# Narrow column groups for the small matmuls in two gaps, and half of the expert sum on ScalarE and GpSimd

### Which function is being tuned?

```python
# layer 0: x = x + rnn(ln_c(x));  t = t + moe(ln_t(t))
def step(h, xg):                       # 1024 steps, 512 wide, 32 images
    h_new = jnp.tanh(xg + h @ w_hh.T)
...
router_probs = _softmax(x @ router_w + router_b)
top_p, top_i = jax.lax.top_k(router_probs, 2)
expert_out = jnp.einsum('bnd,edc->bnec', x, expert_w) + expert_b      # 8 experts
# layer 1: x = x + relu(conv_row(row + previous output row));  then t + ffn(ln_t(t))
Wx = jnp.einsum('bti,hi->bth', x, W)   # batch norm over all of it
def step(yt, wx_t):
    yt = jax.nn.sigmoid(wx_t + yt @ Vt)
```

### What was edited?

TensorE: the stage matmuls of the first two gaps (transpose of the second normalization's input, output layer, expert biases; wx and z) are each issued as four matmuls of 32 weight columns, as the recurrence's own are. The transpose and wx move to other gaps; all six expert matmuls go into the gap behind step 3 (the sixth stood there before), and 14 and 13 convolution matmuls go behind step 2. The transpose's result goes to another PSUM bank.

Expert sum: experts 4 to 7 are scaled by ScalarE into PROD and added up by GpSimd, in a new place of its program behind the split of TC; VectorE scales 0 and 2 before its transpose of step 1, and 1 and 3, now with the total sum, the statistics and wx statistics, behind its transpose of step 2. On GpSimd the second normalization's root goes ahead of the split of TC.

```diff
@@ GpSimd, one slot (conv's work and gather stand before it, as they did)
+                if "ln" in on:
+                    wait_first(pool, mv3_ready, l + 1, pool_waits)
+                    nc.gpsimd.tensor_scalar(V3[:, :], MV3[:, 1:2], EPS_T, None, ALU.add).then_inc(pv3, 1)
+                    pool.wait_ge(pv3, l + 1)
+                    nc.gpsimd.tensor_tensor(R3[:, :], V3[:, :], NHALF[:, 0:1], ALU.pow).then_inc(r3_ready, 1)
                 if "moe" in on:
                     wait_first(pool, tc_ready, o + 1, pool_waits)
                     nc.gpsimd.tensor_copy(TCH[:, :], TC[:, :]).then_inc(tch_ready, 1)
                     pool.wait_ge(tch_ready, o + 1)
                     nc.gpsimd.tensor_tensor(TCL[:, :], TC[:, :], TCH[:, :], ALU.subtract).then_inc(tcl_ready, 1)
...
+                if "put" in on:
+                    wait_first(pool, prod, n + 1, pool_waits)
+                    nc.gpsimd.tensor_tensor(PROD[:, 0:2, :], PROD[:, 0:2, :], PROD[:, 2:4, :], ALU.add
+                                            ).then_inc(prod_sum, 1)
+                    pool.wait_ge(prod_sum, n + 1)
+                    nc.gpsimd.tensor_tensor(PROD[:, 0, :], PROD[:, 0, :], PROD[:, 1, :], ALU.add
+                                            ).then_inc(prod_ready, 1)
@@ ScalarE, behind the tanh of step 0
+                    act.wait_ge(moe_ps, n + 1)
+                    act.wait_ge(gr_ready, n + 1)
+                    act.wait_ge(comb_done, n)
+                    for e in range(NE // 2, NE):
+                        last = nc.scalar.activation(PROD[:, e - NE // 2, :],
+                                                    EPS_BANKS[1][:, (e - NE // 2) * C:(e - NE // 2 + 1) * C],
+                                                    ACT.Copy, scale=GR[:, e:e + 1])
+                    last.then_inc(prod, 1)
...
@@ VectorE
                 state(0)
+                if "ln" in on:
...
+                    nc.vector.bn_stats(ST3[:, :], tok).then_inc(st3, 1)
...
                 def experts(es):
...
                         if e == 1:
-                            ins = nc.vector.tensor_scalar(ACC2[:, :], src, GR[:, 1:2], None, ALU.mult)
...
+                            dve.wait_ge(prod_ready, n + 1)
+                            more = PROD[:, 0, :]
...
-                    experts(range(0, 4))
+                    experts((0, 2))
                 state(1)
+                if "ln" in on:
+                    dve.wait_ge(r3_ready, l + 1)
+                    nc.vector.tensor_scalar(LTOK[:, :], tok, MV3[:, 0:1], R3[:, 0:1],
+                                            ALU.subtract, ALU.mult).then_inc(l_tok, 1)
...
-                    experts(range(4, 5))
...
-                    experts(range(5, NE))
...
+                state(2)
+                if "wx" in on and s != LAG["wx"] % 2:
...
+                    experts((1, 3))
+                    dve.wait_ge(comb, NE // 2 * n + NE // 2)
                     nc.vector.tensor_tensor(ACC[:, :], ACC[:, :], ACC2[:, :], ALU.add).then_inc(comb_done, 1)
...
-                state(2)
@@ TensorE
+            groups = [slice(32 * m, 32 * m + 32) for m in range(4)]
...
                 step(0)
+                if "ln" in on:
...
+                    for m in groups:
+                        last = mm(tok[m, :], T3C[:, half + m.start:half + m.stop], IDN, start=("conv" not in on),
+                                  stop=True, skip_group_check=True)
+                    last.then_inc(t4_ps, 1)
...
                     for k in range(KH):
-                        last = mm(bM[:, 0:TOK], WOUT[:, k, :], H[:, s, k, :, :].rearrange("p s b -> p (s b)"),
-                                  start=(k == 0), stop=(k == KH - 1))
+                        for m in groups:
+                            last = mm(bM[m, 0:TOK], WOUT[:, k, m], H[:, s, k, :, :].rearrange("p s b -> p (s b)"),
+                                      start=(k == 0), stop=(k == KH - 1), skip_group_check=True)
...
+                    for m in groups:
+                        last = mm(bT[m, 0:C], GTX[:, m], EB4[:, :], start=False, stop=True, skip_group_check=True)
...
+                step(1)
+                if "wx" in on:
...
+                    for m in groups:
+                        last = mm(bZ[m, 256 + half:256 + half + TOK], FWT[:, m], LC[:, :], start=True, stop=True,
+                                  skip_group_check=True)
...
                     for k in range(KI):
-                        last = mm(bZ[:, k * TOK:(k + 1) * TOK], WINS[:, k * 128:(k + 1) * 128], XIN[:, s, :],
-                                  start=True, stop=True)
+                        for m in groups:
+                            last = mm(bZ[m, k * TOK:(k + 1) * TOK], WINS[:, k * 128 + m.start:k * 128 + m.stop],
+                                      XIN[:, s, :], start=True, stop=True, skip_group_check=True)
...
-                step(1)
...
-                second, split = (s + LAG["conv"]) % 2, 3 * 5
+                second, split = (s + LAG["conv"]) % 2, 14
...
+                step(3)
                 if "moe" in on:
...
-                    for p in range(5):
-                        expert_part(p)
-                step(3)
...
+                    for p in range(6):
+                        last = expert_part(p)
+                    last.then_inc(moe_ps, 1)
```

More of the change, by code:

```diff
@@ L110, in metaformer @@
         LTOK = sb("LTOK", [128, C])
+        PROD = sb("PROD", [128, NE // 2, C])
         T3C = sb("T3C", [128, 2 * TOK])
@@ L174, in metaformer @@
                              "y2", "added", "stored"))
+        prod, prod_sum, prod_ready = sem("prod"), sem("prod_sum"), sem("prod_ready")
         zero_ready, banks_open, shift_ready = sem("zero_ready"), sem("banks_open"), sem("shift_ready")
@@ L625, in slot @@
                 state(0)
+                if "ln" in on:
+                    tok = bC[:, 256 + 128 * (1 - s):384 + 128 * (1 - s)]
+                    dve.wait_ge(t4_ps, l + 1)
+                    nc.vector.bn_stats(ST3[:, :], tok).then_inc(st3, 1)
+                    wait_first(dve, st3, l + 1, dve_waits)
+                    nc.vector.bn_aggr(MV3[:, :], ST3[:, :]).then_inc(mv3_ready, 1)
                 if "moe" in on:
@@ L636, in experts @@
                 def experts(es):
+                    half = NE // 2
                     for e in es:
-                        src = EPS_BANKS[e // 4][:, (e % 4) * C:(e % 4 + 1) * C]
+                        src = EPS_BANKS[0][:, e * C:(e + 1) * C]
                         acc = (ACC, ACC2)[e % 2]
-                        if e >= 2:
-                            dve.wait_ge(comb, NE * n + e - 1)
+                        more = acc[:, :]
                         if e == 1:
-                            ins = nc.vector.tensor_scalar(ACC2[:, :], src, GR[:, 1:2], None, ALU.mult)
-                        else:
-                            ins = nc.vector.scalar_tensor_tensor(acc[:, :], src, GR[:, e:e + 1], acc[:, :], ALU.mult, ALU.add)
-                        ins.then_inc(comb, 1)
+                            dve.wait_ge(prod_ready, n + 1)
+                            more = PROD[:, 0, :]
+                        elif e >= 2:
+                            dve.wait_ge(comb, half * n + {2: 1, 3: 3}[e])
+                        nc.vector.scalar_tensor_tensor(acc[:, :], src, GR[:, e:e + 1], more, ALU.mult, ALU.add
+                                                       ).then_inc(comb, 1)
                 if "put" in on:
@@ L660, in slot @@
                     last.then_inc(inp_ready, 1)
-                if "ln" in on:
-                    dve.wait_ge(t4_ps, l + 1)
-                    nc.vector.bn_stats(ST3[:, :], bT[:, 256:256 + C]).then_inc(st3, 1)
-                if "put" in on:
-                    experts(range(4, 5))
[L666 to L669, removed]
-                    experts(range(5, NE))
[L671 to L676, removed]
+                state(2)
+                if "wx" in on and s != LAG["wx"] % 2:
+                    dve.wait_ge(wx_ps, w + 1)
+                    nc.vector.bn_stats(WXS[:, bass.ds((w >> 1) & (GROUPS // 2 - 1), 1), :].rearrange("p t s -> p (t s)"),
+                                       bZ[:, 256:256 + 2 * TOK]).then_inc(wxs, 1)
+                if "put" in on:
+                    experts((1, 3))
+                    dve.wait_ge(comb, NE // 2 * n + NE // 2)
                     nc.vector.tensor_tensor(ACC[:, :], ACC[:, :], ACC2[:, :], ALU.add).then_inc(comb_done, 1)
@@ L725, in slot @@
                     dve.wait_ge(gr_ready, o + 1)
[L726 to L729, removed]
             run(slot)(dve)
@@ L839, in slot @@
                 step(0)
+                if "ln" in on:
+                    pe.wait_ge(t3c_ready, (l >> 1) + 1)
+                    pe.wait_ge(y_ready, q >> 1 if "conv" in on else GROUPS // 2)
+                    tok = bC[:, 256 + 128 * (1 - s):384 + 128 * (1 - s)]
+                    half = TOK * ((s + LAG["ln"]) % 2)
+                    for m in groups:
```

(53 more changed lines are left out.)

### Where does the old version spend its time?

How to read it: one execution, slowest core, us unless ns; L and a number is a source line. 1 busy time by engine, 2 the same in 40 slices (tenths; PEclk the granted TensorE clock), 3 DMA queues, 4 the chain that set the end, 5 groups by cost and what they waited for, 6 DMA issues and landing times.

```text
span 4066.0 us, 177778 instructions
## 1 busy us (share of the span) xinstructions
PE 3938.3 (97%) x64922; PEld 3194.4 (79%) x64922; DVE 2471.7 (61%) x10709; ACT 1441.1 (35%) x5316; POOL 1364.2 (34%) x3105
## 2 busy tenths in 40 slices
PE   5799999999999999999999999999999969999998
PEld 4578888888888888888888888888888856666665
DVE  7677777777777777777777777777777721111111
ACT  7533333333333333333333333333333312222222
POOL 5324444444444444444444444444444420000000
PEclk8899999999999999999999999999999969999999
DMA  4200000000000000000000000000000001111111
GB/s 155 55 7 11 11 10 11 10 10 11 10 11 10 10 11 10 11 10 10 15 11 11 10 10 11 10 11 10 10 11 10 7 24 41 46 41 46 41 46 52
DMA packets 218878, 87.89 MB, mean 22 GB/s; under 512 B 139953, under 2 KB 205905, under 8 KB 218705
## 3 DMA queue, kind: packets, MB, share of 16 engines
q1 hardware_dynamic: 215168, 83.91, 8.0%
q10 hardware_dynamic: 3664, 3.37, 0.3%
HBM read 53.70 MB, written 33.55 MB: 21 GB/s over the span
## 4 chain that ended last, share of the span: by engine, by line
PE 93%; DVE 3%; issue 2%; POOL 1%; ACT 1%; ACTq 0%; DVEq 0%; POOLq 0%
PE bank L829 25%; PE bank L887 12%; PE bank L817 11%; PE bank L880 8%; PE bank L955 7%; PE bank L968 7%; PE bank L848 7%; PE bank L951 4%; PE bank L859 3%; PE bank L922 3%; PE bank L868 2%; PE bank L907 1%; PE bank L853 1%; DVE STX L560 1%; PE bank L929 1%
## 5 line engine op out<-in xcount | busy, mean ns | idle before, releaser
L829 PE MATMUL bank<-WHH,H 128*32 128x128 f32 x32768 | 1107.7, 276 | 8.7 <-DVE H L622 8.6
L829 PEld LDWEIGHTS bank<-WHH,H 128*32 128x32 f32 x32768 | 832.8, 109 | 216.1 <-issue 93.0
L817 PE MATMUL bank<-WIH,INP 128*32 128x128 f32 x16384 | 635.5, 273 | 1.5 <-DVE INP L657 1.5
L487 ACT ACTIVATE HTOK<-bank 128x128 f32<-128x128 f32 x1024 | 279.3, 273 | 788.6 <-PE bank L829 777.2
L646 DVE SCALAR_TENSOR_TENSOR ACC<-bank,GR,ACC 128x128 f32<-128x128 f32 x1792 | 549.2, 343 | 2.0 <-ACT ACC L494 1.4
L968 PEld LDWEIGHTS bank<-Y,VT 128*128 128x128 f32 x2048 | 315.1, 191 | 249.9 <-ACT Y L539 249.9
L817 PEld LDWEIGHTS bank<-WIH,INP 128*32 128x32 f32 x16384 | 468.8, 110 | 1.8 <-DVE INP L657 1.8
L955 PE MATMUL bank<-INP 128*128 128x384 bf16 (+1 forms) x1546 | 459.9, 354 | 0.5 <-DVE ACC L741 0.5
L745 DVE TENSOR_SCALAR bank<-INP,SH 128x512 f32<-128x512 f32 x66 | 49.7, 754 | 621.8 <-ACT Y L539 620.6
L968 PE MATMUL bank<-Y,VT 128*128 128x32 f32 x2048 | 412.3, 284 | 0.9 <-ACT Y L539 0.9
L539 ACT ACTIVATE Y<-bank 128x32 f32<-128x32 f32 x1024 | 201.8, 197 | 521.0 <-PE bank L968 521.0
(11 more groups left out here) (143 smaller groups left out, 7289.3 us busy)
## 6 DMA issues: line engine op xcount, KB each, us to landing
CI<-in_x SPq DMA_DIRECT2D x64, 256.0 KB, 2.8
XR<-in_x SPq DMA_DIRECT2D x32, 512.0 KB, 5.3
lt_rows<-LC SPq DMA_DIRECT2D x256, 64.0 KB, 1.6
XR<-lt_rows SPq DMA_DIRECT2D x32, 512.0 KB, 3.2
out<-X SPq DMA_DIRECT2D x8, 2048.0 KB, 8.7
WHH<-in_w_hhT ACTq DMA_DIRECT2D x1, 1024.0 KB
X<-in_conv_w ACTq DMA_DIRECT2D x1, 576.0 KB
WIH<-in_w_ihT ACTq DMA_DIRECT2D x1, 512.0 KB
```

Of the source, the lines that this page charges most:

```text
L487: nc.scalar.activation(HTOK[:, :], bPRE[t % 2][:, 0:128], ACT.Tanh).then_inc(tanh_done, 1)
L817: mm(pre[B * j:B * j + B, 0:128].rearrange("p (k i) -> p k i", k=KH), INP[:, par, k, t * B:(t + 1) * B], of_group(WIH[:, k, :], j), start= ...
L829: last = mm(bPRE[t % 2][B * j:B * j + B, 0:128].rearrange("p (k i) -> p k i", k=KH), H[:, ph, k, pt, :], of_group(WHH[:, k, :], j), start= ...
```

### How long did it take before?

| what | us |
|---|---|
| median of three executions | 4068.35 (4068.15 to 4069.7) |
| profiled execution, its time | 4067.71 |
| profiled execution, its span | 4066.0 |
| one slot, mean of 16 in mid-loop (exponential at 1904.1 to exponential at 2097.7) | 12.10 |
| recurrence chain pieces: tanh L487, transpose L622 | 0.27, 0.31 |
| busy in the stretch 2000 to 3000: PE, DVE, ACT, POOL | 1000.0, 716.7, 360.3, 410.6 |
| POOL R L420 (power), POOL CI L402 (add of 256 columns) | 0.57, 0.73 |
| POOL TCH L413 (cast), TCL L415 (subtract), 128 columns | 0.29, 0.45 |
| DVE L646, one expert's scaled addition | 0.34 |
| DVE L728, wx statistics (slots with s = 1) | 0.43 |
| mean granted TensorE clock, 2000 to 3000 | 1.00 |

### What did the forecast say?

TensorE looked like the bound, with a VectorE, GpSimd and router chain just below taking over: a pair of slots about 24.7 instead of 24.2 us, some 65 us more over 128 pairs, so 4130 us, range 3980 to 4190.

### Faster or slower?

The kernel now needs 0.51% more time.

The changed kernel takes 4089.95 us (median of 5, 4084.8 to 4094.05), the kernel before 4068.51 us (median of 5): ratio 1.0051, 95% interval 1.0036 to 1.0066. It is slower by some 21 us. The profiled execution has a span of 4082.8 us, against 4066.0; by its time, 4084.8 us, it is the shortest of the five, and it shows 16.8 of the 21 us.

A forecast was written before the change was run, and what follows sets the result against it.

The forecast's parts named there:

- TensorE alone would allow 11.2 to 11.4 us a slot: Per loop slot, by TensorE's work only: 11.2 to 11.4 us, some 200 us less over 256 slots; not expected to be reached.
- Slots with s = 0: One of the two alternating slot kinds in the loop: forecast 11.6 to 11.7 us, against 11.92 before.
- the chain through VectorE and the router: With s = 0: VectorE's step 2 transpose at 6.15 us, statistics' aggregate at 7.9, router, next slot at 11.6 to 11.7.
- What grouping saves: In TensorE's slot: removes four changes between narrow and wide weights, 0.1 to 0.2 us each, and evens out the gaps.
- GpSimd is late with s = 1: In the other slot kind, GpSimd's convolution work ends at 4.3 us; four jobs follow, while VectorE could use the sum at 6.9.
- The other way out: GpSimd's additions come in time, both slots end near 11.7 us, about 3970 us; faster by over 0.2% had chance 0.33.
- the sum at 7.7 to 8.1 us and a slot of 13.0 to 13.3 us: With s = 1: GpSimd's late products' sum starts the aggregate near 9.3 to 9.6 us; 3.7 more end the slot, against 12.28.
- A pair: Two successive loop slots, s = 0 and s = 1: about 24.7 instead of 24.2 us, some 65 us more over 128 pairs.
- the loop is all that changes: Whole kernel: the forecast counted only some 65 us more over 128 pairs of slots and no change outside them.
- The late sum reaches TensorE through the exponential: End of slot: the expert sum's statistics release the router, then its exponential, then the next slot, 3.7 us that stay unchanged.

The follow-up runs named there:

- all experts on VectorE: The changed kernel with VectorE scaling and adding all eight experts, ScalarE and GpSimd having no share: 4145.92 us, ratio 1.0188 to the kernel before.

### Why was the prediction right in direction and wrong in size?

The main cause of the measured outcome is the place of two additions in GpSimd's program. In every second slot the sum of four scaled experts comes 0.55 us after VectorE wants it; the router waits for it, the exponential stands ahead of the last tanh, and TensorE idles. With these two additions alone moved ahead of the split of TC (its division into a high and a low part) the kernel took 4010.5 us instead of 4089.95, 79 us less, and was thus 1.4% faster than the kernel before. A second, smaller loss lies behind the loop: with the transposed tokens in a bank of their own there, alone, it took 4074.6 us. With both edits it took 3995.8.

The forecast was 4130 us, some 61 more than before; 21 more were measured. The direction came out right partly by luck. In the profile the loop is only 5.8 us longer, and 16.2 us come from the stretch behind it, which the prediction left out: with that stretch alone put right the kernel is within 0.2% of the one before (ratio 1.0017, 1.0008 to 1.0027).

- **That TensorE alone would allow 11.2 to 11.4 us a slot, but that this would not be reached** (right as far as it was shown). Slots with s = 0 came to 11.60 us from 11.92, on the 11.6 to 11.7 that the chain through VectorE and the router gave; in that slot VectorE's transpose of step 2 began 6.14 us in and the aggregate of the expert sum's statistics 7.88, where 6.15 and 7.9 were forecast. There TensorE's loads wait for VectorE's transpose by 0.16 and 0.17 us, ahead of step 2 and of the next slot. No kernel that ran has a slot below 11.6 us in mid-loop, so 11.2 to 11.4 stays an estimate. The waits speak for it: from 2000 to 3000 the loads of the recurrence wait 65.5 us for the transpose, 0.8 us a slot, and the mean slot of 12.13 less these is 11.3, itself an estimate.
- **What grouping saves: four changes of width at 0.1 to 0.2 us, and more even gaps** (right in kind). With whole columns in the same places the kernel took 4169.2 us, 79 us more, and the slot with s = 0 grew by 0.6 us. Between steps 0 and 1 two changes cost 0.34 us, some 0.17 each. The Trainium skill, page "TensorEngine Tiling (Array Packing)", section "Tiling Modes", under "Key Properties", says that changing the tiling mode drains TensorE. By that rule a change costs time beyond the passes. The trace agrees: the first whole-width load behind the recurrence's narrow ones waits 0.2 us, in four places of a slot before and in two after. Waits of TensorE's loads from 2000 to 3000 (waited for: us in total, times, longest), of the kernel before:

```profile
PEld bank L922 <- issue: 16.5, 83, 0.2
PEld bank L868 <- issue: 16.5, 83, 0.2
PEld bank L887 <- issue: 16.3, 82, 0.2
PEld bank L848 <- ACT LC L527: 8.3, 42, 0.2
PEld bank L848 <- issue: 8.1, 41, 0.2
```

  And of the changed kernel, where the wait for the late transpose is the largest instead:

```profile
PEld bank L846 <- DVE H L639: 65.5, 165, 1.1
PEld bank L921 <- issue: 16.5, 83, 0.2
PEld bank L908 <- issue: 16.3, 82, 0.2
```

- **That GpSimd is late with s = 1** (right, and the cause). Its convolution work ended 4.2 us into the slot (4.3 forecast). Behind it stood the gather (a copy of the next input), the second normalization's root, the split of TC and the two additions, and VectorE waited from 6.90 us into the slot (6.9 forecast). The other way out, that work which starts early or overlaps brings the sum in time and both slots end near 11.7 us, about 3970 us, did not come: GpSimd's row was shorter than forecast, but its sum still came 0.5 us late.
- **How late: the sum at 7.7 to 8.1 us and a slot of 13.0 to 13.3 us** (the step that failed). The sum was there at 7.42 us and the slot took 12.63. The term that was too large is GpSimd's row of work ahead of the sum. The forecast added up durations, with a wait between operations. In the trace gather, root, split and first addition each start as the job before ends (second half of the split at 2022.61 for 0.46 us, addition at 2023.02), and where one operation of these jobs needs the result of the one before, only 0.08 to 0.09 us lie. So the convolution's work ends 0.09 us earlier than forecast, gather, root and split take 1.99 us instead of 2.15 to 2.3, and the additions 1.22 instead of the 1.25 to 1.5 that the forecast leaves them. From the sum to the aggregate (1.58 us, forecast 1.6) and from there to the next slot (3.63, forecast 3.7) the chain was sized nearly rightly. A pair was put at 24.7 us (the two slots as forecast add up to 24.6 to 25.0) and took 24.25: some 58 us over 128 pairs, which is more than the whole miss (4130 - 4089.95 = 40).
- **That the loop is all that changes** (wrong, and not seen). The drain, the stretch behind the last expert sum in which only convolution, second normalization and wx run, was put at nothing, without a reason. It grew by 16.2 us in the profile, for a bank that now holds both the tokens and the convolution: the kernel has one new wait on LTOK (the normalized tokens) ahead of the convolution. In the loop no wait of TensorE for it shows, as LTOK is made 0.5 to 1.5 us before the convolution's first pass; with nothing else in the slot it makes one row of transpose, statistics, root, LTOK and convolution, 15.1 to 15.6 us a pair instead of 11.2 to 11.9. With a bank of its own the drain took 69.1 us instead of 84.0 and the kernel 15 us less. This second miss hid part of the first.
- **The late sum reaches TensorE through the exponential** (right, but not the only way). With the exponential behind the tanh the slot with s = 1 became 0.89 us shorter, but the next one 0.67 longer, as the router's gates then hold VectorE's transpose of step 0; the kernel took 4054.1 us, 36 us less and not the 110 expected.

The tail, which the change does not touch, was 4.8 us shorter in the profile of the changed kernel. In the eight profiles it goes with the granted clock of its first 40 us, in which part of the time is at the 1.2 GHz level and the rest at 2.4 GHz; in the 660 us behind them the mean is 1.00 in every kernel.

| kernel | drain, us | clock, first 40 us of the tail | tail, us |
|---|---|---|---|
| changed | 84.0 | 0.84 | 736.2 |
| additions ahead of the split | 84.1 | 0.81 | 737.0 |
| exponential behind the tanh | 85.8 | 0.76 | 738.5 |
| all experts on VectorE | 85.6 | 0.74 | 738.6 |
| drain with its own bank | 69.1 | 0.68 | 740.4 |
| before | 67.8 | 0.66 | 741.0 |
| whole columns | 84.8 | 0.65 | 741.2 |
| both edits | 70.6 | 0.53 | 744.2 |

The slow drain alone does not make a short tail: with whole columns it has 741.2 us. What sets how long the clock stays low there stays open, with one profile a kernel. The two profiled executions that lie furthest from their kernel's median are those with the shortest tail (changed, 5.2 us below it) and the longest (both edits, 5.7 above). Nor was TensorE's new order without groups and without sharing run by itself.

### What carries over to other kernels?

Where one engine's program serves a recurrence and side work, a job that is moved to an idler engine is priced by its place in that engine's order in each kind of slot, not by the engine's busy share: GpSimd was only 41% busy in mid-loop before the change, and two additions of 1.2 us together, behind the wrong job, cost 79 us. Look at the odd and the even slot separately, and at the stretches in which a shared loop body runs with half of its stages; a wait that is free in the full loop can be the whole chain in the drain. And when a bank is shared to save another, read which new wait came with it.

### What did the runs show of the hardware?

Narrow groups bring almost nothing per pass. The output layer's eight whole-width passes go from first matmul to the next line's in 0.89 us (2006.70 to 2007.59 with whole columns), the same work as 32 passes of 32 columns in 0.87:

```profile
2006.83 1.06 PE L875 MATMUL bank<-H,WOUT 128*32 128x128 f32 x32
2007.70 0.40 PE L881 MATMUL bank<-EB,GTX 128*32 128x128 f32 x8
```

The gain is in the changes of width, two in each gap (to whole columns and back). With whole columns, steps 0 and 1 are 0.34 us further apart, and steps 1 and 2 0.27; in the second gap the grouped form cannot show all that it saves, as its step 2 then waits 0.16 us for VectorE's transpose. For the narrower passes themselves 0.08 us for all eight had been expected (0.01 each), and 0.02 was measured.

The Trainium skill, page "TensorEngine Tiling (Array Packing)", section "Tile-to-Partition Mapping", under "Restrictions", lists fp32 transpose mode among what column tiling disables. No run here tries that form in 32 columns. The kernel before issued the transpose of the tokens as nc.tensor.transpose, one pass in the trace; it is eight passes of plain 32-column matmul now, and those take 0.22 us from start to start (2006.61 to 2006.83).

TensorE idling some 3.5% of mid-loop (964.8 us busy of 1000, against 1000.0 before) left its granted clock at 1.00, the 2.4 GHz level; in the drain, where it was busy 39.6 of 84 us, the mean was 0.67.
